# V's first weight block ahead of Q's, pair 0 of V by exact products, fewer zero matmuls in an eight-core decoder layer

## The diff under test

The stream brings V's block of pair 0 first and Q's second. V of pair 0 is formed by exact products in both halves, one ahead of Q and one behind it, and is no longer cast or subtracted. The head has 9 zero matmuls instead of 12; those between the chunks (3, 1 and 1) become 3 after the second chunk. The first buffer of the ring now holds V's block, so the ninth block (V of pair 2) is issued once `v_mm` is 1, where it was `q_mm`.

```diff
--- before.py
+++ after.py
@@ -48,7 +48,7 @@
 
 def stream_order():
 
-    by_turn = [[("q", 0), ("v", 0)]]
+    by_turn = [[("v", 0), ("q", 0)]]
     for p in range(PAIRS):
         now = [(m, p + 1) for m in "qkv"] if p + 1 < PAIRS else [("rows", j) for j in range(3)]
         if p == 1:
@@ -69,7 +69,7 @@
 
 def whole(k):
 
-    return k in (("q", 0), ("xq", 0), ("xq", 1), ("xk", 0), ("xk", 1))
+    return k in (("v", 0), ("q", 0), ("xq", 0), ("xq", 1), ("xk", 0), ("xk", 1))
 
 
 def high_engine(k):
@@ -435,7 +435,6 @@
                 act.wait_ge(chunk_in[c], 16)
                 act.wait_ge(chunk_in[c + 1], 16)
                 nc.scalar.copy(xt4[:, 0, c:c + 2, :], x_f4[:, c:c + 2, :]).then_inc(x_hi, 1)
-            high(("v", 0))
             q_copy(0)
             for p in range(PAIRS):
                 mine = [k for k in BY_TURN[p + 1] if high_engine(k) == "act"]
@@ -607,7 +606,6 @@
                 dve.wait_ge(x_hi, c // 2 + 1)
                 nc.vector.tensor_tensor(xt4[:, 1, c:c + 2, :], x_f4[:, c:c + 2, :], xt4[:, 0, c:c + 2, :].bitcast(F32),
                                         ALU.subtract).then_inc(x_lo, 1)
-            low(("v", 0))
             for p in range(PAIRS):
                 mine = [k for k in BY_TURN[p + 1] if low_engine(k) == "dve"]
                 if p > 1:
@@ -893,29 +891,27 @@
                     for h in range(2):
                         nc.tensor.matmul(qk_bank[h][:, P:3 * P], first_k[:, c, h * P:(h + 1) * P], x_f4[:, c, :],
                                          start=c == 0, stop=c == DC - 1)
-                    if c == 0:
-                        keep_clock(3)
                     if c == 1:
                         pe.wait_ge(ident_set, 16)
                         residual(0)
                     if c > 0:
                         residual(c)
-                    if c in (1, 2):
-                        keep_clock(1)
+                    if c == 1:
+                        keep_clock(3)
+                def first_v(r):
+                    return exact(v0_bank[:, r * S:(r + 1) * S], lambda c: x_f4[:, c, r * P:(r + 1) * P],
+                                 lambda c: v_raw[:, c * S:(c + 1) * S], range(DC))
+
+                pe.wait_ge(*landing(("v", 0)))
+                first_v(0)
                 pe.wait_ge(*landing(("q", 0)))
                 exact(v_bank[:, 0:S], lambda c: x_f4[:, c, P:2 * P], lambda c: q_raw[:, c * S:(c + 1) * S],
                       range(DC)).then_inc(q_mm, 1)
-
-                pe.wait_ge(*landing(("v", 0)))
-                exact(v0_bank[:, 0:S], lambda c: x_f4[:, c, 0:P], lambda c: v_raw[:, c * S:(c + 1) * S], range(DC))
+                first_v(1).then_inc(v_mm, 1)
                 pe.wait_ge(q_out, 1)
                 transpose_q(0)
                 transpose_q(1)
                 pe.wait_ge(x_lo, 2)
-                pe.wait_ge(*low_count(("v", 0)))
-                slot = w_slot(("v", 0))
-                three(v0_bank[:, S:2 * S], lambda a, c: xt4[:, a, c, P:2 * P],
-                      lambda b, c: w_parts[b][:, slot, c * S:(c + 1) * S], range(DC)).then_inc(v_mm, 1)
                 q_project(1)
                 scores(0)
 
@@ -986,7 +982,7 @@
                 ins.then_inc(o_mm, 1)
 
             pe.wait_ge(zeros_set, 1)
-            keep_clock(12)
+            keep_clock(9)
             first_pair()
             for p in range(1, PAIRS):
                 if p > 1:
```

## The computation

```python
q = einsum('bsd,de->bse', x, wq).reshape(B, S, H, DQ)   # H 32, DQ 192, 128 used in the scores
k, v = the two parts of einsum('bsd,de->bse', x, wkv)   # 32 heads of 128 each
scores = einsum('bqhd,bkhd->bhqk', q[..., :128], k) * DQ ** -0.5     # causal mask, softmax
attn = einsum('bhqk,bkhd->bqhd', probs, v).reshape(B, S, H * DV)
x = layernorm(x + attn @ wo)
```

## The kernel as it stood

| what | value |
|---|---|
| time, 3 runs | 233.47 us median (233.41 to 234.13) |
| the profiled execution's time, its span on the slowest core | 233.39 us, 231.6 us |
| spans of the 8 cores; mean granted clock | 230.2 to 231.6 us; 0.997 to 0.999 |
| TensorE busy | 222.7 us, 96% |
| VectorE, ScalarE busy | 164.1 us, 142.1 us |
| DMA, mean of 16 engines over the span | 46.36 MB, 200 GB/s |
| zero matmuls of L856 | 61, 16.2 us; the first 12 run from 1.19 to 5.52 |
| first weight block | issued by SyncE at 2.58, landed 8.4 us later |
| longest waits of TensorE in the attention part | 1.0 us, for V's copy at L416 |

### Its profile

The page is one execution under the profiler, slowest core; times in us unless marked ns, Lnnn a source line. Parts: engine busy times, 40 slices in busy tenths (PEclk is TensorE's granted clock), DMA queues, the critical chain, the costliest instruction groups (busy, mean ns, idle before and its releaser), DMA issues.

```text
span 231.6 us, 4305 instructions; the slowest of 8 cores (230.2 to 231.6 us)
## 1 busy us (share of the span) xinstructions
PE 222.7 (96%) x1662; PEld 204.9 (88%) x1662; DVE 164.1 (71%) x344; ACT 142.1 (61%) x265; POOL 19.0 (8%) x16
## 2 busy tenths in 40 slices
PE   7999899999999999999999999999999999999980
PEld 3899799999999999999999999999998699988550
DVE  1269795958768595959586675949496587778744
ACT  3188795866767675858576667758585703563310
POOL 0000000041221404040100000000000100000300
PEclk9999999999999999999999999999999999999998
DMA  6999999769687969998787858586846252000001
GB/s 149 287 325 322 338 328 333 183 226 245 209 267 213 304 186 298 281 341 243 275 216 257 204 219 209 180 243 158 233 136 184 91 181 93 1 3 1 0 0 45
DMA packets 13700, 46.36 MB, mean 200 GB/s; under 512 B 1776, under 2 KB 2416, under 8 KB 13552
## 3 DMA queue, kind: packets, MB, share of 16 engines
q1 hardware_dynamic: 13392, 45.89, 65.2%
q10 hardware_dynamic: 288, 0.20, 0.3%
HBM read 45.82 MB, written 0.26 MB: 199 GB/s over the span
## 4 chain that ended last, share of the span: by engine, by line
PE 85%; DMA 5%; issue 5%; DVE 1%; POOL 1%; ACT 1%; POOLq 0%; DVEq 0%
PE bank L842 64%; PE bank L850 7%; DMA raw<-w_stream 5%; PE bank L856 3%; PE bank L1041 3%; PE bank L946 3%; PE bank L894 1%; PE bank L881 1%; PE bank L1071 1%; PE bank L983 1%; POOL raw L388 1%; ACT w_hi L397 0%; DVE raw L655 0%; PE bank L888 0%; POOLq L110 0%
## 5 line engine op out<-in xcount | busy, mean ns | idle before, releaser
L563 DVE TENSOR_TENSOR w_lo<-raw,w_hi 128x1024 fp32r<-128x1024 f32 (+1 forms) x69 | 82.4, 1213 | 6.2 <-ACT w_hi L397 4.7
L842 PE MATMUL bank<-w_hi,xt 128*128 128x256 f32 (+1 forms) x408 | 80.3, 287 | 1.0 <-ACT v L416 1.0
L397 ACT CAST w_hi<-raw 128x1024 fp32r<-128x1024 f32 (+1 forms) x69 | 70.6, 1050 | 4.6 <-DMA raw<-w_stream 4.5
L842 PEld LDWEIGHTS bank<-w_hi,xt 128*128 128x128 f32 x408 | 65.1, 189 | 1.6 <-issue 1.1
L842 PE MATMUL bank<-w_lo,xt 128*128 128x256 f32 (+1 forms) x204 | 57.7, 283 | 0.0
L842 PE MATMUL bank<-xt,w_hi 128*128 128x256 f32 x240 | 44.7, 284 | 0.0
L842 PEld LDWEIGHTS bank<-xt,w_hi 128*128 128x128 f32 x240 | 37.5, 188 | 1.3
L842 PEld LDWEIGHTS bank<-w_lo,xt 128*128 128x128 f32 x204 | 38.5, 189 | 0.2
L842 PE MATMUL bank<-xt,w_lo 128*128 128x256 f32 x120 | 33.6, 280 | 0.0
L592 DVE TENSOR_TENSOR at<-bank,at 128x256 fp32r<-128x256 f32 x15 | 6.4, 424 | 35.5 <-ACT at L424 35.5
L403 ACT ACTIVATE prob<-bank,small 128x256 f32<-128x256 f32 x32 | 14.9, 472 | 13.0 <-DVE small L573 13.0
(11 more groups left out here) (134 smaller groups left out, 274.7 us busy)
## 6 DMA issues: line engine op xcount, KB each, us to landing
raw<-w_stream SPq DMA_DIRECT2D x70, 512.0 KB, 7.0
raw<-ctx_cols SPq DMA_DIRECT2D x6, 512.0 KB, 7.6
raw<-ctx_rows SPq DMA_DIRECT2D x6, 512.0 KB, 5.7
rows<-ffn_rows SPq DMA_DIRECT2D x1, 1152.0 KB, 10.8
first<-first_in SPq DMA_DIRECT2D x4, 256.0 KB, 4.6
raw<-ctx_rows SPq DMA_DIRECT2D x1, 256.0 KB, 3.4
raw<-ctx_cols SPq DMA_DIRECT2D x1, 132.0 KB, 8.7
mask<-mask_in SPq DMA_DIRECT2D x1, 128.0 KB, 11.6
```

Source lines behind the costliest of these rows:

```text
L397: nc.scalar.copy(parts(k)[0], raw_of(k)).then_inc(hi_done["act"], 1)
L563: nc.vector.tensor_tensor(lo, raw_of(k), hi.bitcast(F32), ALU.subtract).then_inc(lo_done["dve"], 1)
L842: ins = nc.tensor.matmul(out_, lhs(a, st), rhs(b, st), start=start and k == 0, stop=stop and k == n - 1)
```

## A guess before measuring

TensorE, busy 96% of the span, was taken to bound the kernel. A delay of 1.4 us less 0.96 absorbed left 0.4, so 233.9; with the ninth block's landing moving little, it predicted 234.0 us, range 233.3 to 235.3.

## On the chip

The kernel needs nearly the same time, 0.39% more.

In 20 executions the changed kernel took 234.36 us in the median (233.74 to 236.5), the kernel before 233.5 us in 20; the ratio is 1.0039, 95% interval 1.0024 to 1.0055. So the change costs about 0.9 us. On a second chip, 12 more executions gave a ratio of 1.0012 (0.9984 to 1.0039).

A forecast was written before the change was run, and what follows sets the result against it.

The forecast's parts named there:

- Q's product ends later: Pair 0: Q's product ends near 14.5 instead of 12.8, so pair 1's Q low part is ready at 17.25, wanted at 16.1.
- The 1.4 us of delay in all: Near 18 us TensorE's stream runs about 1.4 us late, some 0.2 of it from the K block behind the low part.
- The exact half of V: Pair 0 on TensorE: an exact half of about 1.75 us replaces a split one of 1.4, 0.35 us more.
- V's saved cast and subtraction: ScalarE and VectorE, pair 0: the freed work doesn't help, as the next cast and subtraction wait for Q's copy.
- The five zero matmuls fewer: Head of TensorE: they buy nothing, as the first weight block lands at 11.0 and TensorE already starts on it at 11.04.
- A later idle time of TensorE: Before pair 2's Q product TensorE idled 0.96 us for V's copy; this absorbs part of the 1.4, leaving 0.4 us.
- The later issue of the ninth weight block: Issued near 16.3 instead of 13.06; its landing at 25.7 was to move by little, up to half a microsecond.
- The strongest rival: The 3.2 us later issue moves the landing at 25.7 by 1.5 us or more: about 235.1; slower in all 0.42.

## Looking back

### Why the time came out near the forecast, and which of its terms did not

The main cause of the 0.9 us is the place of Q's product: behind V's first half, with Q's transposes behind V's second. With only that differing, the median core takes 0.9 us more (231.6 against 230.7 us, new zero matmuls) or 1.1 us more (1.4 against 0.3 us over the kernel before, old ones, each taken beside that kernel on its own chip). It shows as a stage: from the first product of a weight block to the first transpose of pair 1 TensorE needs 9.0 us with Q first and 10.2 with V first, 0.8 us of it a wait for the low part of pair 1's Q weight that all eight cores have. The order of the stream, of the products and of the transposes, and with them the issue of the ninth weight block, were moved together in these runs; which of them weighs most was not separated further. Step by step from the kernel before, the median core took 0.4 us less with the new zero matmuls alone, 0.2 more than that with V exact as well, and 0.9 more with Q behind V: 0.7 in all.

The forecast of 234.0 us (measured 234.36) rested on five steps. The measured ratio of 1.0039 lies just outside the band of 0.3% that was given a chance of 0.50, in the part above it that was given 0.42.

- Q's product ends later, ScalarE's copy, the cast and the subtraction follow, and TensorE starts pair 1 at 17.25 instead of 16.1: right. It started at 17.20 on the same core. The 1.4 us of delay in all was 1.35 there (the first transpose of pair 1 went from 19.67 to 21.02).
- The exact half of V costs 0.35 us: right in size on TensorE, not in effect. It was no term of the sum either, as the low part set the start of pair 1. With V exact and nothing else changed, the shortest stage of any core from first product to pair 1's first transpose rose by 0.27 us, from 8.63 to 8.90, but the median stayed (9.0 against 9.1); the median core took 0.3 us more, with a ratio of 1.0018 whose interval (0.9998 to 1.0038) includes no change. The forecast took V's saved cast and subtraction as worthless. Before, the stage ranged up to 9.7 us and some cores waited 0.2 us for V's low part; with V exact seven of eight cores took 8.9 to 9.05. That it was the saved work that closed the range fits this, and was not tested apart.
- The five zero matmuls fewer buy nothing, as TensorE must wait for the first weight block at 11.0 anyway: wrong. Taken alone on the kernel before, their change made the median core 0.4 us faster; the old ones put back on the changed kernel made it 0.7 us slower. The landing 8.4 us after the issue, at 11.0, was the latest of the eight cores: on the other seven the block landed 6.9 to 7.9 us after it. On the same core of the changed kernel it landed 7.1 us after its issue, at 9.7, and TensorE reached it at 10.82 without a wait.
- A later idle time of TensorE, 0.96 us ahead of pair 2's Q product, absorbs two thirds of the delay: right on core 5, wrong as a size for the kernel. Core 5 got back 1.4 us between the transposes of pairs 1 and 2 (12.03 us before, 10.63 after), which took back all of its 1.35 us, and ended 0.2 us later by what came behind. But five of the eight cores took 10.63 to 10.65 us there before and had nothing to give. The row was read on the slowest core (two shared that place), which was late by this very wait: from pair 1's first transpose to its end it took 211.9 us, seven others 210.5 to 211.4.
- The later issue of the ninth weight block (V of pair 2) moves its landing by little, or makes it later: wrong in direction, without effect. It was issued at 16.20 instead of 13.06 and landed at 23.4 instead of 25.7, after 7.2 us instead of 12.64.

So the time came out near in part by luck, because two errors worked against each other: the absorbed time was too large for the typical core, and the gain of the zero matmuls, 0.4 to 0.7 us, was counted as nothing. The strongest rival, a landing that moves out and sets the stream, did not occur.

### What to carry to other kernels

When two first products compete for the head of an in-order engine, try first the one whose result other engines must copy, cast or transpose; the one that nothing waits for is filler to run under those copies. Moving a single cast forward in the list of a busy engine can merely hand the wait to the next item (0.81 us became 0.51 and 0.31). Read idle time that is to absorb a delay on every core, not on the slowest one; and fillers at the head are no gift here: a zero matmul at the slow rate holds the real work behind it for 0.43 us.

### What the runs showed of the hardware

TensorE's rate doubled at a moment that differed from core to core and from run to run. Loads of weights for the zero matmuls, core 0 of the changed kernel with the old zero matmuls (timeline of the weight loads: start, duration; the steps between starts are the matmuls'):

```profile
5.01 0.15 PEld L854 LDWEIGHTS bank<-zeros 128*128 128x128 bf16 x1 [0.28 <-issue]
5.43 0.15 PEld L854 LDWEIGHTS bank<-zeros 128*128 128x128 bf16 x1 [0.28 <-issue]
5.86 1.04 PEld L892 LDWEIGHTS bank<-first 128*128 128x128 f32 x4 [0.28 <-issue]
```

A matmul of 512 columns takes 0.43 us here, and 0.216 later (three take 0.65 us in the changed kernel's chain of waits). The steps of 0.43 ended between 3.7 and 5.4 us in the profile of before, and went on to 5.86 us here on seven of the eight cores, while the granted clock reads 1.00 in all of this time. By the Trainium skill, TensorE: Matmul & The Clock Gate, the section "Wait — 56ns, not 53.3ns?", a matmul of 512 columns starts 426.7 ns after its forerunner at 1.2 GHz and 215.7 ns at 2.4 GHz; both agree with the steps here. The same page of the Trainium skill, under "What's actually happening", says that the number of slow matmuls at the start of one and the same kernel varies from run to run. The profiles here agree: with the same 12 zero matmuls the slow steps ended by 5.4 us in one and at 5.76 or later in another. This is the likely reason why the shorter head helps: with 9 zero matmuls the first chunk's product starts at 5.0 at the latest, with 12 it started anywhere from 5.1 to 6.3.

A long wait cost more than its length. After core 0 of the changed kernel had stood still for 2.49 us, its granted clock was lower for the next two stretches (stretch, its length, busy time of each engine, then granted clock, DMA share, GB/s):

```profile
14.60:17.50 2.90, 1.89 (x10) 1.42 (x8) 0.00 (x0) 1.32 (x3) 0.00 (x0) 1.00 0.89 285
17.50:22.00 4.50, 3.02 (x20) 3.05 (x21) 3.78 (x6) 3.60 (x7) 0.00 (x0) 0.82 0.99 386
22.00:26.00 4.00, 4.00 (x29) 4.00 (x29) 3.91 (x9) 3.53 (x8) 0.00 (x0) 0.78 1.02 320
```

In stretches of 1 us it read 1.00 up to 19.5 us, then 0.93, then 0.50 from 20.5 to 23.5 us, which is the lower of its two levels (1.2 GHz), and 1.00 again from 24.5. It executed 29 matmuls from 22 to 26 us where core 5 executed 37. From the first product to pair 1's first transpose core 0 needed 13.25 us where the others needed 10.2, 3.05 more, of which the longer wait is 1.7. It ended at 234.7 us, 3.1 over the median of the eight. Cores with the wait of 0.8 us kept a granted clock of 1.00 in the same stretches. That such late landings make the longest executions of the changed kernel (this one took 236.5 us) fits this one profile; it was not tested by itself.
